# First stage of a transformer block: the next tile's row statistics and normalisation placed one pair of groups sooner

**Trace summary.** One profiled execution on the slowest core, in us unless ns is written; L12 is line 12 of the kernel. 1 busy time (PEld: TensorE's weight loads), 2 busy tenths in 40 slices (PEclk: granted clock), 3 DMA queues, 4 the chain that ended last, 5 costly groups with the idle time before them and its releaser, 6 DMA issues.

```text
span 3140.0 us, 39622 instructions
## 1 busy us (share of the span) xinstructions
PE 3031.8 (97%) x14977; PEld 2046.3 (65%) x14977; DVE 1873.2 (60%) x2970; ACT 1548.1 (49%) x2837; POOL 1699.5 (54%) x718
## 2 busy tenths in 40 slices
PE   7989899999999999999999998799999999999999
PEld 5777655555555555555555453588888888888887
DVE  4668688888888888888888784633333333222222
ACT  4433377777777777777777676332223232111111
POOL 4654488888888888888888786421222200000000
PEclk8999999999999999999999998899999999999999
DMA  6665499998999989999898897332222201221110
GB/s 242 223 184 158 136 202 196 191 208 182 202 196 194 208 182 202 195 194 205 185 203 191 193 209 153 110 108 81 81 81 81 74 30 32 81 81 54 54 54 27
DMA packets 172325, 460.07 MB, mean 147 GB/s; under 512 B 24020, under 2 KB 57896, under 8 KB 140200
## 3 DMA queue, kind: packets, MB, share of 16 engines
q0 software_dynamic: 32256, 234.90, 37.1%
q1 hardware_dynamic: 139352, 221.60, 23.6%
q10 hardware_dynamic: 528, 1.05, 0.1%
HBM read 141.86 MB, written 80.74 MB: 71 GB/s over the span
## 4 chain that ended last, share of the span: by engine, by line
PE 77%; DMA 7%; issue 7%; DVE 4%; POOL 4%; ACT 1%; SPq 1%; POOLq 0%; DVEq 0%; ACTq 0%
PE b_s L1002 15%; PE b_o L1050 13%; PE b_m L986 13%; PE e_g L1569 11%; PE e_a L1569 11%; PE e_y L1580 10%; DMA b_qs<-scratch_m 3%; DMA scratch_m<-b_m_lo 3%; PE e_p L1514 3%; POOL a_q_lo L366 2%; POOL a_yq L359 1%; PE b_s L969 1%; DVE b_mpart L934 1%; DVE e_oa_f L1414 1%; DVE e_h_lo L1393 0%
## 5 line engine op out<-in xcount | busy, mean ns | idle before, releaser
L934 DVE TENSOR_REDUCE b_mpart<-b_m 128x1 f32<-128x512 f32 x1960 | 1198.0, 681 | 284.2 <-PE b_m L986 284.2
L881 ACT ACTIVATE b_pt<-b_s 128x512 f32<-128x512 f32 x1824 | 972.0, 600 | 344.9 <-PE b_s L1002 338.5
L895 POOL TENSOR_TENSOR b_acc<-b_acc,b_pt 128x2048 f32<-128x2048 f32 x200 | 971.7, 4858 | 4.5 <-DMA b_pt<-b_pt 0.4
L1002 PE MATMUL b_s<-b_qs,b_ks 98*128 98x512 f32 x2048 | 850.5, 417 | 34.5 <-DMA b_qs<-scratch_m 13.4
L986 PE MATMUL b_m<-b_ks,b_qs 96*128 96x512 f32 x1960 | 756.0, 406 | 0.0
L1002 PEld LDWEIGHTS b_s<-b_qs,b_ks 98*128 98x128 f32 x2048 | 389.3, 190 | 349.7 <-issue 192.4
L986 PEld LDWEIGHTS b_m<-b_ks,b_qs 96*128 96x128 f32 x1960 | 372.1, 190 | 131.3 <-DVE b_mpart L934 57.9
L1050 PE MATMUL b_o<-b_pt,b_vg 128*32 128x512 f32 x3648 | 448.4, 604 | 0.0
L1449 DVE SCALAR_TENSOR_TENSOR e_u_lo_f<-e_a,keep_chan,e_u_lo_f 128x512 f32<-128x512 f32 x128 | 96.0, 750 | 543.5 <-PE e_a L1569 543.4
L1569 PE MATMUL e_g<-e_h_hi,e_w 128*128 128x512 f32 x1024 | 338.8, 392 | 17.9 <-DVE e_w L1397 9.8
L1569 PE MATMUL e_a<-e_h_hi,e_w 128*128 128x512 f32 x1024 | 338.0, 391 | 0.0
(11 more groups left out here) (152 smaller groups left out, 3341.2 us busy)
## 6 DMA issues: line engine op xcount, KB each, us to landing
b_pt<-b_pt POOLq DMA_DIRECT2D x175, 1024.0 KB, 8.6
b_pt<-b_pt_last POOLq DMA_DIRECT2D x25, 1024.0 KB, 8.4
b_pt_last<-b_pt POOLq DMA_DIRECT2D x24, 1024.0 KB, 8.9
scratch_qk_hi<-a_q_hi SPq DMA_DIRECT2D x64, 256.0 KB
scratch_qk_lo<-a_q_lo SPq DMA_DIRECT2D x64, 256.0 KB
b_qs<-scratch_qk_hi SPq DMA_DIRECT2D x64, 256.0 KB, 6.2
b_ks<-scratch_qk_hi SPq DMA_DIRECT2D x28, 512.0 KB, 5.7
scratch_v<-a_vsb SPq DMA_DIRECT2D x32, 256.0 KB, 2.7
```

The costliest lines, as they stand in the source:

```text
L881: act.activation(tile(u, kt)[:, h, :], ps_s[:, score_place(i) % LEAD, :], ACT.Exp, scale=SCALE).then_inc(p_ready, 1)
L895: pool.tensor_tensor(acc[u % 2][:], acc[u % 2][:], tile(u, 2 * n + 3), ALU.add).then_inc(pool_added, 1)
L934: dve.tensor_reduce(mpart[n % 2][:, i // 4, i % 4:i % 4 + 1], ps_m[:, at, :], AX.X, ALU.max).then_inc(max_done, 1)
L1002: pe.matmul(ps_s[:, place % LEAD, :], ks[n // NJ % 2][0:QR, h, kt * P:(kt + 1) * P], qs[n % 4][0:QR, h, :], start=True, stop=True).then_in ...
```

**Starting point.**

| | before |
| --- | --- |
| time, median of 3 (lowest to highest) | 3148.76 us (3147.24 to 3157.14) |
| profiled execution: own time, span | 3142.0 us, 3140.0 us |
| TensorE matmuls, busy | 3031.8 us, 97% of the span |
| VectorE busy | 1873.2 us, 60% |
| ScalarE busy | 1548.1 us, 49% |
| GpSimd busy | 1699.5 us, 54% |
| granted TensorE clock, mean | 0.984 |

**Task.**

```python
tp = _swiglu(time_emb @ w_t1 + b_t1) @ w_t2 + b_t2
shift1, scale1, shift2, scale2 = jnp.split(tp, 4, axis=-1)
h = _rmsnorm(x, g1) * (1.0 + scale1[:, None, :]) + shift1[:, None, :]
x = x + _mha(h, w_qkv, b_qkv, w_ao, b_ao, n_head)      # rotary q and k, softmax over 2048 keys
h = _rmsnorm(x, g2) * (1.0 + scale2[:, None, :]) + shift2[:, None, :]
x = x + _ffn(h, w_fc, b_fc, w_fo, b_fo)
return x

def _rmsnorm(x, g):
    return x * jax.lax.rsqrt(jnp.mean(x * x, axis=-1, keepdims=True) + EPS) * g
```

**Patch.** The squares of the next tile's rows go on ScalarE ahead of the first pair's rounding instead of behind it, the root behind the first pair instead of the second, the normalisation behind the second instead of the third. On VectorE the means go behind group 1 instead of 3, and the Newton step behind group 3 instead of 5. No instruction is added or taken away; the order on ScalarE and VectorE changes in tiles 0 to 6. What each instruction waits for stays as it was.

```diff
@@ scalar(act) @@
         for blk in range(TILES):
+            if blk + 1 < TILES:
+                squares(blk + 1)
             for p in range(NP):
                 round_q(blk, p)
                 if blk + 1 < TILES:
                     if p == 0:
-                        squares(blk + 1)
+                        roots(blk + 1)
                     if p == 1:
-                        roots(blk + 1)
-                    if p == 2:
                         normalise(blk + 1)
@@ vector(dve) @@
                 if blk >= FIRST_AT:
                     first["vector"](dve, at[t], at[t + 1])
+                if more and t == 1:
+                    means(blk + 1)
                 if more and t == 3:
-                    means(blk + 1)
-                if more and t == 5:
                     rstd(blk + 1)
```

**Estimate beforehand.** TensorE was taken as the pacing engine; about 2 us won in tile 0, 1 us in each of tiles 1 to 3, about 1 us lost in tiles 4 to 6: 4 us less, 3145 us, range 3132 to 3155.

**After the run.** About level: a run takes 0.18% less time than it did.

| | before | changed |
| --- | --- | --- |
| time, median (lowest to highest) | 3148.34 us (3142.97 to 3157.14, 12 runs) | 3142.45 us (3136.89 to 3146.81, 12 runs) |
| ratio to before, 95% interval | | 0.9982 (0.9973 to 0.9990) |
| profiled execution: own time, span | 3142.0 us, 3140.0 us | 3142.1 us, 3140.1 us |
| first matmul of the attention stage, in the trace | 377.67 us | 375.19 us |

The changed kernel is faster by 5.9 us in the medians (3148.34 - 3142.45); the ratio makes it 0.18%, which is within 0.3%. So the pair of spans can't show the 5.9 us. What one trace can carry is the first stage: it ends 2.5 us sooner (377.67 - 375.19).

The account below looks back on a forecast made before the run.

Parts of the forecast that it names:

- held most likely: Whole kernel: time within 0.3% of the kernel before, chance 0.71; faster by over 0.3% had 0.2, slower 0.09.
- Tile 0: First tile of the first stage: about 2 us won.
- Tiles 1 to 3: Wait and slow matmuls, 5.8 us a tile, go; TensorE stalls about 1 and 2.5 us; 1 us won in each tile.
- late squares: ScalarE's squares follow the previous tile's last value read, hold up VectorE, and most of the 5.8 us is given back.
- The squares were to end about 12 us into the tile: ScalarE's squares, taken as 3.2 us, end there if tiles start 5.8 us sooner and the store queue only some 2.
- Tiles 4 to 6: Tiles where maxima share VectorE: about 1 us lost together.
- the queue would follow by only some 2 us: Store queue comes only some 2 us sooner while tiles start 5.8 us sooner, so squares end late.
- The strongest way to the other side: Tiles 4 to 6: VectorE's wait for squares holds up maxima, 3 us more each, nothing won before: 3158 us; slower by over 0.3%: 0.09.

**Why the time came out near the prediction, and where its steps missed.**

**The main cause.** The change makes the normalised rows ready before TensorE has done a tile's eighth group. TensorE's four waits for them (13.2 us in all, up to 3.8 us each, with slow matmuls behind each) are gone, and tile 4 begins 6.3 us sooner, at 190.14 us instead of 196.44. With the squares alone put sooner, all four waits stayed at 13.2 us in sum and the time did not move (ratio 1.0004). With squares and means left in their old places, and only root, Newton step and normalisation sooner, the waits were gone and the stage ended 3.7 us sooner than before (373.93 us against 377.67). So the win comes from these later steps; they were not tried one by one.

Of the 6.3 us, 3.8 are given back before the stage ends. In tile 4 it is 2.3 us, since the queue that stores and loads in one fixed order came only 1.9 us sooner (value stores of tile 3 at 191.18 us against 193.09): TensorE's wait for the keys went from 3.5 to 7.9 us. In tile 5 it is 1.5 us, nearly all of it slow matmuls behind a wait of 2.11 us that the kernel before has too; the granted clock behind it was 0.59 and 0.85, and 1.00 before. With the first two value stores put further ahead in that queue, the changed kernel's stage ended 7.55 us sooner and the whole took 3132.83 us, ratio 0.9964 (0.9952 to 0.9977), against 0.9982 for the change itself.

**The time.** Predicted were 3145 us and 4 us won; measured are 3142.45 us and 5.9 us (ratio 0.9982, interval 0.9973 to 0.9990, so 3 to 8.5 us), within 0.3%, as was held most likely. All 4 us were forecast for the first stage, and there the trace shows only 2.5 us. So that the forecast time lies near the measured one is in part luck. The other 3 us lie behind the stage, where the order of no instruction changed. There eight profiled executions with different first stages took from 2759.1 to 2765.9 us (the three whose stage ended soonest 2765.7 to 2765.9 us, the other five 2759.1 to 2765.1), so a single trace can't say whether these 3 us belong to the change. That stays open.

**Tile 0.** About 2 us were forecast, for a wait of 1.9 us; tile 1 begins 3.0 us sooner (72.37 against 75.35). The matmuls behind the wait ran slow before (granted clock 0.50 at 60 to 62 us), and that time came back too.

**Tiles 1 to 3.** The step was: 5.8 us of wait and slow matmuls go, most of it is given back through late squares, 1 us is left in each. The sum holds (3.3 us won against 3 forecast), but by luck, for the single tiles don't: tile 1 lost 1.8 us, tile 2 won 3.8, tile 3 won 1.4. In tile 3 the mechanism is as described: VectorE waits 5.76 us at the means, TensorE stalls 0.62 us (forecast about 1) and, behind the Newton step, 2.02 us (forecast 2.5). With squares and means put back both stalls were gone and tile 3 took 36.8 us instead of 39.5. So these stalls are real and are caused by the late squares. In tile 2 they didn't come at all, and in tile 1 there was one of 0.71 us. The squares were to end about 12 us into the tile and ended 12.7 us into it; they themselves take 2.5 us (160.86 to 163.41 us), not the 3.2 put down for them, which adds up durations that overlap.

The Trainium skill, "TensorE: Matmul & The Clock Gate", section "Architectural detail: the array is 16× 32×32, not 1× 128×128", says that the queues of ScalarE and VectorE are strictly first in, first out. The trace agrees: VectorE stood 5.76 us at an instruction of 0.17 us, and for most of that time the group behind it was ready.

**What the sum left out.** At tile 1's and tile 2's end TensorE waits 3.60 and 1.49 us for a bank that ScalarE's value read frees. Both waits stand there in every kernel tried that has the sooner Newton step and normalisation. VectorE hands three groups on at once after the Newton step (4.03 us of products in one run), so GpSimd gets the last two pairs close together, ScalarE waits for it at the last pair's rounding, and the next tile's rows and the values are read late. In tile 1 ScalarE also rounds weights of the output projection there, 2.17 us ahead of the value read, which is the distance between the two waits. The prediction looked at TensorE's query banks only. Behind the 3.60 us the clock was granted at 0.56 and 0.58 for eight microseconds (104 to 112 us); this and the stall of 0.71 us are what made tile 1 longer than before, where a wait of 3.76 us was followed by 0.62 and 0.96.

**Tiles 4 to 6.** This is the step that missed most: 1 us lost together was forecast, 3.6 us were lost (2.3, 1.5 and -0.2). The forecast knew that the queue would follow by only some 2 us, and it used this for the squares, but not for the key loads, which stand in the same queue. TensorE reached the maxima of tile 4 sooner and waited 4.4 us longer for the same keys, with its clock granted at 0.50 around that wait's end. When tile 4 was made to begin another 3.2 us sooner, by putting squares and means back, that wait grew by another 3.5 us, to 11.4 us; with the values stored sooner the keys landed 5.0 us sooner and tile 4 took 47.2 us instead of 50.1. Where tile 4's maxima were moved behind its eighth group, the wait for keys vanished, but one of 5.09 us for reductions behind the last pair took its place, and the stage ended only 0.4 us sooner. So the late last pair is a second limit right behind the keys; how much of tile 4 each would cost alone wasn't separated. Tile 5's 1.5 us have no such reason in the waits: they are the slow clock told above. It was at 1.00 in four variants of the changed kernel (squares and means back, values stored sooner, means one group later, tile 4's maxima moved), each with a wait of 2.11 or 2.33 us in that place. Why it fell in the one and not in the others stays open.

**The strongest way to the other side** was VectorE held up by squares in tiles 4 to 6, also for the maxima, with 3 us more in each. It did not come. In tile 4 VectorE waits 5.71 us for the squares, but that ends at 202.90 us, ahead of the first maxima at 211.80 us. In tiles 5 and 6 the means are read without a wait, and the Newton step stalls the maxima by 2.11 us in both kernels, behind group 3 as behind group 5.

**What to carry to other kernels.**

When an engine's wait is taken away, ask what else that engine will reach sooner, and list everything that hangs on the queue that doesn't move: here the same 1.9 us of the store queue set the squares, the value reads and the key loads. A small instruction that waits is as long as its wait for all that stands behind it in its engine's order; put it after the last piece of work that is ready anyway (moving the 0.17 us means by one group took away stalls of 0.71 and 0.62 us). When a win ends at a store queue, the order in that queue is the next thing to try: two stores moved ahead took the ratio from 0.9982 to 0.9964, as much again as the change. And before a tile's gain is put down to a change, compare its waits and its clock: tile 5's 1.5 us were lost with waits that had hardly changed.

**What the hardware showed that was not expected.**

The Newton step is four dependent instructions on 128x4 values behind a reciprocal of 0.17 us, and takes 5 us, since most of them take about 1.2 us. GpSimd's operations take 1.27 us, and the ends fall together. VectorE in tile 5 of the changed kernel:

```profile
255.62 0.16 DVE L79 TENSOR_TENSOR a_newton<-a_rstd 128x4 f32<-128x4 f32 x1
255.81 1.15 DVE L81 TENSOR_TENSOR a_newton<-a_newton,a_ms 128x4 f32<-128x4 f32 x1
257.00 1.23 DVE L83 TENSOR_SCALAR a_newton<-a_newton 128x4 f32<-128x4 f32 x1
258.26 1.20 DVE L85 TENSOR_TENSOR a_rstd<-a_rstd,a_newton 128x4 f32<-128x4 f32 x1
```

GpSimd in the same stretch:

```profile
254.38 2.56 POOL L359 TENSOR_TENSOR a_yq<-a_prod 128x512 f32<-128x512 f32 x2 [3.93 <-DVE a_prod L478]
256.91 2.53 POOL L366 TENSOR_TENSOR a_q_lo<-a_yq,a_q_hi 128x512 fp32r<-128x512 f32 x2
```

Two operations of GpSimd end at 256.94 us (254.38 + 2.56) and the next two at 259.44 us; VectorE's end at 256.96, 258.23 and 259.46 us. The one that slipped in at 255.62 us, where GpSimd passed from one operation to the next, took 0.16 us. The means took 0.17 us in tile 3 with GpSimd idle, and 1.06 us before, with GpSimd at work. With the squares and means put back, the Newton step of tile 3 outlasted GpSimd's work, which ended at 167.71 us (165.18 + 2.53), and its last two operations took 0.17 and 0.16 us:

```profile
167.77 0.17 DVE L83 TENSOR_SCALAR a_newton<-a_newton 128x4 f32<-128x4 f32 x1
167.97 0.16 DVE L85 TENSOR_TENSOR a_rstd<-a_rstd,a_newton 128x4 f32<-128x4 f32 x1
```

The Trainium skill, "SBUF — State Buffer", section "Terms", calls the port pair that VectorE and GpSimd share an exclusive lock, held for a whole instruction. The rows agree with that. No run was made to take GpSimd's work away, so the cause is read from the times of the rows and not shown by an experiment.

TensorE's slow stretches go with its idle ones. In tile 4 of the changed kernel, at the end of the 7.9 us wait for the keys and behind it (us; busy and count; clock; DMA share; GB/s):

```profile
207.00:213.00 6.00, 1.20 (x3) 0.50 0.84 228
213.00:219.00 6.00, 6.00 (x19) 0.66 0.45 174
```

The granted clock falls to 0.50, the lower of its two levels (1.2 of 2.4 GHz), and the six microseconds behind, at 0.66, hold 19 matmuls, where a full stretch at 1.00 holds 27 to 32 (six such stretches from 219 to 273 us). But a wait of one length does not always bring the same clock. In tile 5 TensorE waits 2.11 us, in the changed kernel until 261.43 us, and with the means one group later until 259.40 us. The three microseconds around each wait's end, the changed kernel first:

```profile
261.00:264.00 3.00, 2.57 (x6) 0.59 0.52 171
```

With the means one group later:

```profile
259.00:262.00 3.00, 2.51 (x10) 1.00 0.51 170
```
